# Eight PSUM slots, a second bias row spread by TensorE, a reordered attention tail and an eighth expert in token order

## The chip, the cores and the metric

The kernel runs on all 8 cores of one Trainium2 chip, one batch of 256 tokens per core. Each core has a TensorE (PE in the rows; PEld is its weight load), a VectorE (DVE), a ScalarE (ACT), a GpSimd (POOL) and a SyncE (SP, which only issues transfers). The metric is the device time in microseconds of the slowest core, so a core that is early in an execution counts for nothing. Unless another core is named, rows are of core 6, the slowest of the profiled execution.

## The reference

One block of an adaptive-layernorm transformer: twelve layers of linear attention (no softmax), then a mixture of eight gated experts of which each token keeps two.

```python
mod = (silu(c) @ wmod).reshape(B, 6, 1, 128); sa, ca, ga, sb, cb, gb = mod   # gates kept at |g| >= 0.25
h = layernorm(x) * (1 + ca) + sa
y = h
for i in range(12):                          # 16 heads of 8
    q, k, v = split(y @ Wqkv[i].T + bqkv[i])
    y = (q @ k^T / sqrt(8)) @ v @ Wproj[i].T + bproj[i] + y
x = x + ga * y
h = layernorm(x) * (1 + cb) + sb
score = softmax(h @ Wg.T); comb = the two largest scores, divided by their sum, zero elsewhere
for e in range(8):
    a, b = split(h @ W1[e].T + b1[e])         # 256 + 256 columns
    out += (a * sigmoid(b) @ Wo.T + bo) * comb[:, e]
x = x + gb * out
```

## The kernel before

**Attention.** There is no softmax, so a layer is carried as 128x128 matrices: `t` and `u` (what the layer does to the input and to its second moments), `k`, `gv`, `q`, `gq`, the masked product `m` and the products `s` and `gs`. TensorE makes each of them in a PSUM bank, VectorE or ScalarE copies it to SBUF with its bias, and the next product reads the copy. Layers follow each other strictly; one layer has about 3.15 us of TensorE work, nearly without gaps. The k and v biases reach all 128 partitions in `bkv_sb`. Layer 0's row is loaded alone into `bkv_rows` (one partition, the rest zero) and added by a product with ones; layers 1, 2 to 3, 4 to 7 and 8 to 11 are loaded by `load_biases` on SyncE's queue, each row repeated for 128 partitions by the transfer. In layer 0 VectorE's `copy_k(1)` and GpSimd's `gv_bias` of layer 1 wait for the first of these loads (`bkv_first_in`).

**Between attention and experts.** The `attn` products give the new x twice (once for ScalarE's squares, once for VectorE's copy `xc1`). VectorE makes `rstd_diag`, TensorE turns the normalised x (`turned_z`), VectorE reads it into `h_hi`, `h_t` and `h_lo` (the matmul operands are split into a rounded and a remaining part). Meanwhile TensorE writes the biases of the first six units into their banks (`bias(n)`).

**Router and experts.** TensorE makes the logits; VectorE runs a chain of about a dozen small instructions on 128x16 tiles (`largest`, `below`, `equal`, `over`, `order`, `score`, `order_top`, `kept`), whose last result `kept` every gate needs. A unit is one expert for one tile of 128 tokens (t is 0 or 1): three products of 512 columns into one PSUM bank (`hidden_high`, `hidden_low`), a sigmoid on ScalarE, and `gate(n)` on VectorE, which writes `gm`. GpSimd adds the `gm` of the experts into `acc`, one 128x256 addition per expert and tile, each behind the one before. Seven experts are 14 units on six banks; a unit n of 6 or more needs the gate of unit n-6. Its bias comes from TensorE, or from ScalarE's copy of `b1_wide` for the units in `BY_ACT`. The eighth expert (`TURNED`) is computed the other way round, hidden columns on partitions (`turned_part`, `sig_turned`, `gm_turned`, `turned_product`), and joins the output through `base`.

**The end.** TensorE turns `acc` and the last expert's `gm` into one bank per tile, ScalarE copies it (`acc_t`), TensorE multiplies by `wo_gain`, VectorE makes `out_sb`, and the two tiles are stored. `wo_gain`, `bo_gain` (the output weights and bias times the gate gb) and `x1` (the residual) are GpSimd's. Every engine runs its own list in the written order; semaphores alone order them.

## Time and profile before

| what | us |
|---|---|
| median of 3 timed runs | 72.48 (71.9 to 72.57) |
| the profiled execution | 71.68 |
| its span, first to last instruction, slowest core (6) | 70.0 |
| spans of the other seven cores | 68.5 to 69.2 |
| TensorE busy in core 6 | 65.1 (93%) |
| GpSimd busy in core 6 | 42.0 (60%) |

The profiled execution's time is 1.7 us more than its longest span, and 0.8 us under the median of the timed runs. The granted TensorE clock was 0.998 or more on every core, 2.4 GHz. The busy shares are means over stages that differ: the stage says what counts. In the rows a number in front is the start in us from the first instruction, the next the duration in us; "x2" counts the instructions merged in a row (a 32-bit product is two), and a bracket is the idle time of the engine before it and what ended that.

### The profile page before, as it was taken

Reading aid. Unit: us, or ns where it says so; the run is one execution under the profiler, and the core shown is the slowest. Engines: PE = TensorE matmul, PEld = TensorE weight load, DVE = VectorE, ACT = ScalarE, POOL = GpSimd, SP = SyncE. Lnnn points to the kernel's source line nnn. Section 1 sums busy time; section 2 is a strip of 40 time slices with the busy share of each in tenths; the row PEclk is TensorE's granted clock in tenths of the full one; section 3 lists DMA queues with packets and bytes.
Section 4 is the critical chain, followed back from the end, with each engine's and each line's share of the span. In section 5 each row is a group of like instructions: output and inputs, shape, how many; then the busy total and the mean of one; then the engine's idle time right before and its main releaser. Section 6 shows DMA issues by size and latency. Waiting matters only on the chain.

```text
span 70.0 us, 1485 instructions; the slowest of 8 cores (68.5 to 70.0 us)
## 1 busy us (share of the span) xinstructions
PE 65.1 (93%) x458; PEld 59.5 (85%) x458; DVE 43.0 (61%) x163; ACT 37.6 (54%) x119; POOL 42.0 (60%) x78
## 2 busy tenths in 40 slices
PE   4999999399999999999999999999999999999950
PEld 4999999399999999999999999978968748879940
DVE  0074670555472728686857758772677798799460
ACT  0653324425243354768685945684851789877400
POOL 6336000796968273999999998399005139996000
PEclk9999999999999999999999999999999999999999
DMA  0988999999999999979820000000000000000002
GB/s 0 225 140 226 162 88 322 407 312 298 319 290 342 313 345 309 337 226 344 317 65 0 0 0 0 9 0 0 0 0 0 5 0 0 0 0 0 9 0 75
DMA packets 5274, 9.59 MB, mean 137 GB/s; under 512 B 1409, under 2 KB 2562, under 8 KB 5010
## 3 DMA queue, kind: packets, MB, share of 16 engines
q1 hardware_dynamic: 4832, 9.29, 46.2%
q10 hardware_dynamic: 434, 0.21, 1.1%
q8 instruction: 4, 0.07, 0.3%
q14 instruction: 4, 0.03, 0.1%
HBM read 9.36 MB, written 0.13 MB: 136 GB/s over the span
## 4 chain that ended last, share of the span: by engine, by line
PE 71%; DMA 13%; DVE 5%; SPq 3%; issue 2%; POOL 1%; ACT 1%; DVEq 0%; POOLq 0%; ACTq 0%
PE bank L330 69%; DMA bkv_sb<-b_kv 13%; PE bank L333 2%; SPq L173 1%; DVE out_sb L1023 1%; POOL gv_bias L252 1%; ACT bank L712 1%; DVE gm L941 1%; SPq L180 1%; SPq L179 1%; DVE base L1017 1%; SPq L178 1%; DVE gv L775 0%; DVE largest L955 0%; DVE order_top L973 0%
## 5 line engine op out<-in xcount | busy, mean ns | idle before, releaser
L252 POOL TENSOR_SCALAR gv_bias<-bkv_sb,g_col 128x128 f32<-128x128 f32 x11 | 6.7, 605 | 6.2 <-DMA bkv_sb<-b_kv 6.2
L768 DVE SCALAR_TENSOR_TENSOR k<-bkv_sb,bank 128x128 f32<-128x128 f32 x11 | 3.2, 289 | 10.9 <-PE bank L330 8.9
L656 ACT ACTIVATE s<-bank 128x128 f32<-128x128 f32 x12 | 3.3, 278 | 10.5 <-PE bank L330 10.4
L256 POOL TENSOR_SCALAR gq_bias<-ones_g,bq_left 128x128 f32<-128x128 f32 x9 | 5.4, 602 | 4.3 <-ACT bq_left_mean L643 4.3
L259 POOL TENSOR_SCALAR u_bias<-ones_g,beta 128x128 f32<-128x128 f32 x10 | 7.6, 761 | 0.0
L330 PE MATMUL bank<-w_sb,tu 128*128 128x128 f32 x44 | 6.9, 275 | 0.0
L330 PE MATMUL bank<-tu,w_sb 128*128 128x128 f32 x42 | 6.8, 279 | 0.0
L941 DVE SCALAR_TENSOR_TENSOR gm<-bank,kept,sig 128x256 f32<-128x256 f32 x14 | 6.2, 477 | 0.7 <-ACT sig L700 0.6
L330 PE MATMUL bank<-w_sb 128*128 128x256 f32 x22 | 6.6, 381 | 0.0
L330 PE MATMUL bank<-gv,k 128*128 128x128 f32 x24 | 5.5, 310 | 1.2 <-DVE gv L775 1.1
L635 ACT ACTIVATE w_ahead<-bank 128x256 f32<-128x256 f32 x11 | 4.2, 384 | 3.6 <-PE bank L330 3.6
L330 PEld LDWEIGHTS bank<-w_sb,tu 128*128 128x128 f32 x44 | 6.0, 192 | 0.1
L330 PE MATMUL bank<-w_hi,h_hi 128*128 128x512 f32 x14 | 5.9, 422 | 0.2 <-ACT bank L712 0.2
L700 ACT ACTIVATE sig<-bank 128x256 f32<-128x256 f32 x14 | 5.1, 380 | 1.4 <-PE bank L330 1.3
L330 PEld LDWEIGHTS bank<-tu,w_sb 128*128 128x128 f32 x42 | 5.7, 192 | 0.1
L324 POOL TENSOR_TENSOR acc<-acc,gm 128x256 f32<-128x256 f32 x8 | 5.7, 749 | 0.0
L330 PE MATMUL bank<-w_lo,h_hi 128*128 128x512 f32 x14 | 5.6, 396 | 0.0
L330 PE MATMUL bank<-w_hi,h_lo 128*128 128x512 f32 x14 | 5.5, 402 | 0.0
L330 PE MATMUL bank<-ones 128*128 128x128 f32 x20 | 4.4, 400 | 1.0 <-POOL ones L214 1.0
L286 POOL TENSOR_TENSOR w_lo<-w_sb,w_hi 128x512 fp32r<-128x512 f32 x4 | 5.1, 1270 | 0.0
L862 DVE TENSOR_TENSOR m<-bank,head_mask 128x128 f32<-128x128 f32 x12 | 3.5, 292 | 2.5 <-PE bank L330 2.4
L648 ACT ACTIVATE w_hi<-w_sb 128x512 fp32r<-128x512 f32 x8 | 5.0, 625 | 0.0
(204 smaller groups left out, 184.7 us busy)
## 6 DMA issues: line engine op xcount, KB each, us to landing
w_sb<-w_layer SPq DMA_DIRECT2D x11, 320.0 KB, 10.2
w_sb<-w_t SPq DMA_DIRECT2D x2, 1024.0 KB, 14.9
bkv_sb<-b_kv SPq DMA_DIRECT2D x2, 512.0 KB, 10.3
b_wide<-b_sel SPq DMA_DIRECT2D x1, 1024.0 KB, 12.6
bkv_sb<-b_kv SPq DMA_DIRECT2D x1, 256.0 KB, 10.0
wmod_sb<-wmod_rest SPq DMA_DIRECT2D x1, 256.0 KB, 17.0
w_sb<-w_layer SPq DMA_DIRECT2D x1, 192.0 KB, 3.8
c_mod_sb<-c_mod ACTq DMA_DIRECT2D x1, 128.5 KB, 3.0
```

Of the source, the lines that this page charges most:

```text
L252: nc.gpsimd.tensor_scalar(gv_bias[:, layer, :], bkv_sb[:, layer, SECOND], g_col[:], None, ALU.mult).then_inc(S["gv_bias_ready"], 1)
L256: nc.gpsimd.tensor_scalar(gq_bias[:, layer, :], ones_g[:], bq_left[:, layer:layer + 1], None, ALU.mult).then_inc(S["gq_bias_ready"], 1)
L259: nc.gpsimd.tensor_scalar(u_bias[:, layer, :], ones_g[:], beta[:, layer:layer + 1], None, ALU.mult).then_inc(S["u_bias_ready"], 1)
L286: nc.gpsimd.tensor_tensor(w1_lo[:, e, :], w1_sb[:, e, :], f32(w1_hi[:, e, :]), ALU.subtract).then_inc(S["low_by_pool"], 1)
L324: nc.gpsimd.tensor_tensor(acc[:, t], before, gm[:, e, t], ALU.add).then_inc(S["acc_step"], 1)
L330: return nc.tensor.matmul(dst, lhs_t, rhs, start=start, stop=stop, skip_group_check=True)
L635: nc.scalar.activation(w_ahead[:, layer % AHEAD, :], spare_bank[:, BOTH], ACT.Copy).then_inc(S["ahead_ready"], 1)
L648: nc.scalar.activation(w1_hi[:, e, :], w1_sb[:, e, :], ACT.Copy).then_inc(S["w1_rounded"], 1)
L656: nc.scalar.activation(s[:], s_bank[:, FIRST], ACT.Copy).then_inc(S["s_ready"], 1)
L700: nc.scalar.activation(sig[:, n % SLOTS, :], unit_slots[:, n % SLOTS, H:H1], ACT.Sigmoid).then_inc(S["sig_ready"], 1)
L862: nc.vector.tensor_tensor(m[:], m_bank[:, FIRST], head_mask[:], ALU.mult).then_inc(S["m_ready"], 1)
L941: nc.vector.scalar_tensor_tensor(out=gm[:, e, t, :], in0=unit_slots[:, n % SLOTS, 0:H], scalar=kept[:, t, e:e + 1], in1=sig[:, n % SLOTS, ...
```

## The change

- **Bias row of layer 1.** Its repeated load leaves SyncE's queue. `bkv_rows` holds the rows of layers 0 and 1 in one partition; TensorE multiplies ones by the second (`rows_bank`, 256 columns), ScalarE copies the result to `bkv_sb` (`bkv_first_ready`). One of the two `keep_warm` products ahead of it goes (`UNTIL_W`).
- **Layer 11.** ScalarE instead of VectorE makes `q`, and makes the copies of the gb row there instead of in layer 10. The rounding of `b1_hi` goes from ScalarE to GpSimd.
- **GpSimd.** The products with the gb row wait for `h_lo`.
- **Ahead of the router.** TensorE writes biases 0 and 2 only before the turned products, the others between them, and 5 and 3 behind the first units' high parts.
- **Experts.** Eight slots, so units 6 and 7 wait for no gate; all eight experts are units (16), and the turned products, `base` and their waits go. GpSimd's sum has two more additions. The bias is written by ScalarE three units ahead (`AHEAD_BY`).

```diff
-WARM_UP, UNTIL_W = 8, 2
+WARM_UP, UNTIL_W = 8, 1
+AHEAD_BY = 3
-    TURNED = E - 1
-    UNITS = TURNED * NT
-    BY_ACT = (6, 7, 9, 10, 11, 13)
+    UNITS = E * NT
+    BY_ACT = (8, 9, 10, 11, 13, 15)
-        SLOTS = 6
+        SLOTS = 8
+        acc_banks, main_banks = bank[:, 2:4], bank[:, 4:6]
+        def slot(n):
+            return bank[:, (n + 2) % SLOTS, :]
...
-            load_biases(1, 2, "bkv_first_in")
...
+                if layer == 5:
+                    pool.wait_ge(S["b1_sel_in"], 16)
+                    nc.gpsimd.tensor_copy(b1_hi[:], b1_raw).then_inc(S["b1_rounded"], 1)
...
+            pool.wait_ge(S["h_lo_ready"], NT)
             pool.wait_ge(S["gb_step"], 2)
             nc.gpsimd.tensor_tensor(gb_row, sign2[:, SECOND], size2[:, SECOND], ALU.mult).then_inc(S["gb_ready"], 1)
...
-            for e in range(1, TURNED - 1):
+            for e in range(1, E - 1):
...
             keep_warm(q_bank, UNTIL_W)
+            pe.wait_ge(S["bkv_rows_in"], 16)
+            mm(rows_bank[:, BOTH], ones[:], bkv_rows[:, 2 * P:4 * P]).then_inc(S["rows_mm"], 1)
...
+                elif n > 5:
+                    if n == 7:
+                        pe.wait_ge(S["route"], 4)
                     bias(n)
...
+            act.wait_ge(S["rows_mm"], 1)
+            nc.scalar.activation(bkv_sb[:, 1, :], rows_bank[:, BOTH], ACT.Copy).then_inc(S["bkv_first_ready"], 1)
...
+                if layer == LAST:
+                    act.wait_ge(S["q_done"], L)
+                    act.wait_ge(S["bq_ready"], 2 * LAST)
+                    nc.scalar.activation(q[:], q_bank[:, FIRST], ACT.Identity,
+                                         bias=bq_left_mean[:, LAST:L]).then_inc(S["q_ready"], 1)
...
-                nc.vector.scalar_tensor_tensor(out=out_sb[:, t, :], in0=main_banks[:, t, FIRST], scalar=inv[:, t:t + 1],
-                                               in1=base[:, t, :], op0=ALU.mult, op1=ALU.add).then_inc(S["out_ready"], 1)
+                nc.vector.scalar_tensor_tensor(out=out_sb[:, t, :], in0=main_banks[:, t, FIRST], scalar=inv[:, t:t + 1],
+                                               in1=x1_bo[:, t, :], op0=ALU.mult, op1=ALU.add).then_inc(S["out_ready"], 1)
```

TensorE behind the attention products and up to the logits, before. `b_parts,sel_r` is a unit's bias, `rstd_diag,xc` the turned x, `w_hi,h_hi` and `w_lo,h_hi` a unit's high parts, `wg_sb,h_t` a logit product:

```order
L330 MATMUL bank<-b_parts,sel_r 128x512 [waits b1_ready,sel_ready]
L330 MATMUL bank<-b_parts,sel_r 128x512 x2
L330 MATMUL bank<-b_parts,sel_r 128x512 [waits xc1_ready]
L330 MATMUL bank<-rstd_diag,xc 128x128 [waits diag_scaled] x2
L330 MATMUL bank<-b_parts,sel_r 128x512 [waits mod2_copied]
L330 MATMUL bank<-b_parts,sel_r 128x512
L330 MATMUL bank<-w_hi,h_hi 128x512 [waits h_hi_ready,low_by_dve,low_by_pool]
L330 MATMUL bank<-w_lo,h_hi 128x512
L330 MATMUL bank<-w_hi,h_hi 128x512 [waits h_hi_ready]
L330 MATMUL bank<-w_lo,h_hi 128x512
L330 MATMUL bank<-wg_sb,h_t 128x8 [waits small_in,h_ready]
L330 MATMUL bank<-wg_sb,h_t 128x8
```

and after:

```order
L329 MATMUL bank<-b_parts,sel_r 128x512 [waits b1_ready,sel_ready]
L329 MATMUL bank<-b_parts,sel_r 128x512
L329 MATMUL bank<-rstd_diag,xc 128x128 [waits diag_scaled]
L329 MATMUL bank<-b_parts,sel_r 128x512
L329 MATMUL bank<-rstd_diag,xc 128x128 [waits diag_scaled]
L329 MATMUL bank<-b_parts,sel_r 128x512 [waits xc1_ready]
L329 MATMUL bank<-w_hi,h_hi 128x512 [waits h_hi_ready,low_by_dve,low_by_pool]
L329 MATMUL bank<-w_lo,h_hi 128x512
L329 MATMUL bank<-b_parts,sel_r 128x512 [waits mod2_copied]
L329 MATMUL bank<-w_hi,h_hi 128x512 [waits h_hi_ready]
L329 MATMUL bank<-w_lo,h_hi 128x512
L329 MATMUL bank<-b_parts,sel_r 128x512
```

The turned products stand behind two and three biases instead of four, and two biases now stand between the first units' high parts and the logits.

GpSimd from the gb row to its end, before (`sign`, `size` and `gates` make the gate, `bo_gain` and `wo_gain` multiply by it, `x` is the residual, `acc` the sum of experts):

```order
L300 TENSOR_SCALAR sign<-raw_gates 128x128 [waits gb_copied]
L302 TENSOR_SCALAR size<-gate_size 128x128
L305 TENSOR_TENSOR gates<-sign,size 128x128 [waits gb_step]
L308 TENSOR_TENSOR bo_gain<-bo_sb,gates 128x128 [waits small_in,gb_ready]
L310 TENSOR_TENSOR wo_gain<-wo_sb,gates 128x128 x2
L315 TENSOR_SCALAR x<-xc 128x128 [waits h_lo_ready]
L315 TENSOR_SCALAR x<-xc 128x128
L324 TENSOR_TENSOR acc<-gm 128x256 [waits gm_ready] x2
L324 TENSOR_TENSOR acc<-acc,gm 128x256 [waits acc_step,gm_ready] x8
```

and after:

```order
L298 TENSOR_SCALAR sign<-raw_gates 128x128 [waits gb_copied]
L300 TENSOR_SCALAR size<-gate_size 128x128
L304 TENSOR_TENSOR gates<-sign,size 128x128 [waits gb_step,h_lo_ready]
L307 TENSOR_TENSOR bo_gain<-bo_sb,gates 128x128 [waits small_in,gb_ready]
L309 TENSOR_TENSOR wo_gain<-wo_sb,gates 128x128 x2
L314 TENSOR_SCALAR x<-xc 128x128 [waits h_lo_ready]
L314 TENSOR_SCALAR x<-xc 128x128
L323 TENSOR_TENSOR acc<-gm 128x256 [waits gm_ready] x2
L323 TENSOR_TENSOR acc<-acc,gm 128x256 [waits acc_step,gm_ready] x10
```

`gates`, `bo_gain` and the two `wo_gain` now wait for `h_lo` as `x` does, and the sum has ten instead of eight additions behind its first two.

TensorE's last instructions before (`ident,acc` and `ident,gm` turn the sum and the last units, `wo_gain,gm_turned` is the eighth expert's output, `wo_gain,acc_t` the others'):

```order
L333 MATMUL bank<-ident,gm 128x128 x2
L333 MATMUL bank<-ident,acc 128x128 [waits gm_ready]
L333 MATMUL bank<-ident,acc 128x128
L333 MATMUL bank<-ident,gm 128x128 x2
L330 MATMUL bank<-wo_gain,gm_turned 128x128 [waits gm_turned_ready,sig_turned_ready,wo_gain_ready]
L330 MATMUL bank<-wo_gain,gm_turned 128x128
L330 MATMUL bank<-wo_gain,gm_turned 128x128 [waits gm_turned_ready]
L330 MATMUL bank<-wo_gain,gm_turned 128x128
L330 MATMUL bank<-wo_gain,acc_t 128x128 [waits acc_t_ready]
L330 MATMUL bank<-wo_gain,acc_t 128x128
L330 MATMUL bank<-wo_gain,acc_t 128x128 [waits acc_t_ready]
L330 MATMUL bank<-wo_gain,acc_t 128x128
```

and after:

```order
L332 MATMUL bank<-ident,acc 128x128 [waits acc_step]
L332 MATMUL bank<-ident,acc 128x128
L332 MATMUL bank<-ident,acc 128x128 [waits acc_step]
L332 MATMUL bank<-ident,acc 128x128
L332 MATMUL bank<-ident,gm 128x128 [waits gm_ready]
L332 MATMUL bank<-ident,gm 128x128
L332 MATMUL bank<-ident,gm 128x128 [waits gm_ready]
L332 MATMUL bank<-ident,gm 128x128
L329 MATMUL bank<-wo_gain,acc_t 128x128 [waits acc_t_ready,wo_gain_ready]
L329 MATMUL bank<-wo_gain,acc_t 128x128
L329 MATMUL bank<-wo_gain,acc_t 128x128 [waits acc_t_ready]
L329 MATMUL bank<-wo_gain,acc_t 128x128
```

The eighth expert's products are gone, each turn of `acc` waits for its tile's last addition, and the turns of `gm` stand behind both.

## Rows read from the trace of the kernel before

**Rows 1.** Span and mean granted TensorE clock of core 0, the second slowest.

```profile
core 0: 69.2 us, clock 1.000
```

**Rows 2.** The chain that ended last, core 6: start us, us, what.

```profile
3.12 9.17 DMA bkv_sb<-b_kv
```

**Rows 3.** Timeline of core 6, layer 0 into layer 1: start us, us, engine, line.

```profile
7.29 0.39 PE L330 MATMUL bank<-bkv_rows,plus_inv 128*128 128x128 f32 x2
...
8.97 0.43 PE L330 MATMUL bank<-gv,k 128*128 128x128 f32 x2
...
12.31 0.29 DVE L768 SCALAR_TENSOR_TENSOR k<-bkv_sb,bank 128x128 f32<-128x128 f32 x1 [2.00 <-DMA bkv_sb<-b_kv]
...
13.65 0.46 PE L330 MATMUL bank<-gv,k 128*128 128x128 f32 x2 [1.12 <-DVE gv L775]
```

**Rows 4.** The same stretch on core 0.

```profile
9.46 0.43 PE L330 MATMUL bank<-gv,k 128*128 128x128 f32 x2
...
12.11 0.29 DVE L768 SCALAR_TENSOR_TENSOR k<-bkv_sb,bank 128x128 f32<-128x128 f32 x1 [1.31 <-PE bank L330]
...
12.87 0.47 PE L330 MATMUL bank<-gv,k 128*128 128x128 f32 x2
```

**Rows 5.** Timeline of core 6, VectorE in the router.

```profile
53.45 0.25 DVE L955 MAX8 largest<-bank 128x8 f32<-128x8 f32 x2 [0.32 <-PE bank L330]
...
54.17 0.18 DVE L964 TENSOR_TENSOR equal<-equal,rank 128x16 f32<-128x16 f32 x1
...
54.58 0.18 DVE L966 SCALAR_TENSOR_TENSOR order<-over,equal 128x16 f32<-128x16 f32 x1 [0.23 <-DVE equal L964]
...
55.71 2.05 DVE L941 SCALAR_TENSOR_TENSOR gm<-bank,kept,sig 128x256 f32<-128x256 f32 x5
```

**Rows 6.** Timeline of core 6, the sum of the experts on GpSimd.

```profile
57.06 1.44 POOL L324 TENSOR_TENSOR acc<-gm 128x256 f32<-128x256 f32 x2 [2.64 <-DVE gm L941]
...
58.46 5.66 POOL L324 TENSOR_TENSOR acc<-acc,gm 128x256 f32<-128x256 f32 x8
```

**Rows 7.** Timeline of core 6, the last instructions.

```profile
64.66 0.38 PE L333 MATMUL bank<-ident,acc 128*128 128x128 f32 x2
...
65.30 0.82 ACT L722 ACTIVATE acc_t<-bank 128x256 f32<-128x256 f32 x2 [0.61 <-PE bank L333]
...
66.43 1.06 PE L330 MATMUL bank<-wo_gain,acc_t 128*128 128x128 f32 x8
...
67.22 0.71 DVE L1023 SCALAR_TENSOR_TENSOR out_sb<-bank,inv,base 128x128 f32<-128x128 f32 x2
```

**Rows 8.** Timeline of core 6, GpSimd ahead of its bias tile of layer 6.

```profile
27.29 0.60 POOL L256 TENSOR_SCALAR gq_bias<-ones_g,bq_left 128x128 f32<-128x128 f32 x1 [1.44 <-ACT bq_left_mean L643]
```

**Rows 9.** Timeline of core 6, from attention to the router, TensorE and VectorE.

```profile
49.72 1.17 PE L330 MATMUL bank<-b_parts,sel_r 128*128 128x512 f32 x4
...
50.54 0.29 DVE L913 TENSOR_SCALAR rstd_diag<-ident,rstd 128x128 f32<-128x128 f32 x1
50.73 0.64 PE L330 MATMUL bank<-rstd_diag,xc 128*128 128x128 f32 x4
```

**Rows 10.** Timeline of core 6, TensorE: first products of units 2 and 4.

```profile
53.82 0.39 PE L330 MATMUL bank<-w_hi,h_hi 128*128 128x512 f32 x1
...
55.22 0.39 PE L330 MATMUL bank<-w_hi,h_hi 128*128 128x512 f32 x1
```

**Rows 11.** Timeline of core 6, GpSimd between layer 11 and the experts.

```profile
47.07 0.46 POOL L305 TENSOR_TENSOR gates<-sign,size 128x128 f32<-128x128 f32 x1
...
48.02 0.86 POOL L310 TENSOR_TENSOR wo_gain<-wo_sb,gates 128x128 f32<-128x128 f32 x2
...
53.23 1.20 POOL L315 TENSOR_SCALAR x<-xc 128x128 f32<-128x128 f32 x2 [4.35 <-DVE h_lo L924]
```

**Rows 12.** Timeline of core 6, two VectorE products of 128x128 from SBUF.

```profile
44.54 0.29 DVE L812 SCALAR_TENSOR_TENSOR ga_diag<-ident,gates 128x128 f32<-128x128 f32 x1
...
62.02 0.81 DVE L1004 SCALAR_TENSOR_TENSOR x_bo<-bo_gain,bo_share,x 128x128 f32<-128x128 f32 x1
```

More of the change, by code:

```diff
@@ L93, in adaln_attention_moe @@
         w_ahead = sb("w_ahead", [P, AHEAD, 2 * P])
-        bkv_sb, bkv_rows = sb("bkv_sb", [P, L, 2 * P]), sb("bkv_rows", [P, 2 * P])
+        bkv_sb, bkv_rows = sb("bkv_sb", [P, L, 2 * P]), sb("bkv_rows", [P, 4 * P])
         bcol_sb = sb("bcol_sb", [P, 2, L])
@@ L201, in _ @@
                 sp.dma_start(dst, src).then_inc(S["small_in"], 16)
-            sp.dma_start(b1_wide[:], b1_sel[3:TURNED, 0:H1].partition_broadcast(P)).then_inc(S["b1_wide_in"], 16)
-            with nc.allow_non_contiguous_dma(reason="a row of 512 biases turned into columns"):
-                sp.dma_start(b1_cols[:], b1_sel[TURNED, 0:H1].rearrange("(j p) -> p j", p=P)
-                             ).then_inc(S["b1_cols_in"], 16)
+            sp.dma_start(b1_wide[:], b1_sel[4:E, 0:H1].partition_broadcast(P)).then_inc(S["b1_wide_in"], 16)
             out_v = out.rearrange("(p t) c -> t p c", t=NT)
@@ L510, in _ @@
             bias(2)
-            bias(4)
-            pe.wait_ge(S["xc1_ready"], 1)
-            bias(1)
             for t in range(NT):
@@ L518, in _ @@
                 mm(turned_z[t], xc1[:, t, FIRST], rstd_diag[:, t, :]).then_inc(S["z_turned"], 1)
-            pe.wait_ge(S["mod2_copied"], 1)
-            bias(5)
-            bias(3)
+                if t == 0:
+                    bias(4)
+            pe.wait_ge(S["xc1_ready"], NT)
+            bias(1)
             def hidden_high(n):
@@ L537, in _ @@
             hidden_high(0)
+            pe.wait_ge(S["mod2_copied"], 1)
+            bias(5)
             pe.wait_ge(S["h_hi_ready"], 2)
             hidden_high(1)
+            bias(3)
             pe.wait_ge(S["h_ready"], 2)
@@ L555, in _ @@
                 hidden_low(n)
[L558 to L564 removed]
+            for t in range(NT):
+                pe.wait_ge(S["acc_step"], (E - 3) * NT + t + 1)
                 for j in range(NJ):
                     turn(acc_banks[:, t, tokens(j)], acc[:, t, tokens(j)], start=(j == 0), stop=False)
[L568 to L578 removed]
             for t in range(NT):
                 pe.wait_ge(S["gm_ready"], UNITS - 1 + t)
[L581 to L585 removed]
+                for j in range(NJ):
+                    last = turn(acc_banks[:, t, tokens(j)], gm[:, E - 1, t, tokens(j)], start=False)
+                last.then_inc(S["acc_turned"], 1)
             pe.wait_ge(S["wo_gain_ready"], 1 + NJ)
[L588 to L593 removed]
             for t in range(NT):
@@ L606, in _ @@
             act.wait_ge(S["rows_cleared"], 1)
-            act.dma_start(bkv_rows[0:1, :], b_kv[0:1]).then_inc(S["bkv_rows_in"], 16)
+            act.dma_start(bkv_rows[0:1, :], b_kv[0:2].rearrange("(o l) c -> o (l c)", o=1)).then_inc(S["bkv_rows_in"], 16)
             act.wait_ge(S["neg_half_built"], 1)
@@ L674, in _ @@
                     nc.scalar.activation(gate_size[:, FIRST], ga_bank[:, FIRST], ACT.Abs).then_inc(S["ga_copied"], 1)
-                if layer == 4:
-                    act.wait_ge(S["b1_sel_in"], 16)
-                    nc.scalar.activation(b1_hi[:], b1_raw, ACT.Copy).then_inc(S["b1_rounded"], 1)
                 if 5 <= layer < 5 + E // 2:
@@ L870, in _ @@
                                                    op0=ALU.mult, op1=ALU.add).then_inc(S["u_ready"], 1)
-                else:
+                elif layer < LAST:
                     dve.wait_ge(S["q_done"], layer + 1)
@@ L980, in _ @@
             after_noted()
-            for n in range(SLOTS):
+            for n in range(6):
                 gate(n)
@@ L984, in _ @@
             noted(nc.vector.tensor_reduce(two[:], kept[:], AX.X, ALU.add))
-            gate(SLOTS)
+            gate(6)
             after_noted()
@@ L988, in _ @@
                                                  op0=ALU.mult, op1=ALU.add))
-            gate(SLOTS + 1)
+            gate(7)
             after_noted()
             noted(nc.vector.reciprocal(inv[:], denom[:]))
-            gate(SLOTS + 2)
+            gate(8)
             after_noted()
             noted(nc.vector.tensor_tensor(bo_share[:], two[:], inv[:], ALU.mult))
-            noted(nc.vector.tensor_tensor(turned_share[:], kept[:, :, TURNED], inv[:], ALU.mult))
-            gate(SLOTS + 3)
+            gate(9)
             after_noted()
@@ L999, in _ @@
             dve.wait_ge(S["x1_ready"], NT)
-            for n in range(SLOTS + 4, UNITS):
+            for n in range(10, UNITS):
                 gate(n)
```

109 lines of the change are left out of this document (29 added, 80 removed).

## The prediction

> **What bounds the kernel now.** I read the spans of the cores first, because the slowest sets the time. The profiled execution took 71.68 us, its slowest core (6) 70.0, and the next, core 0, 69.2 [rows 1]; the other six ended between 68.5 and 69.2. So whatever is peculiar to core 6 is worth at most 0.8 us to the metric unless the other cores have it too. The chain of waits of core 6 opens with a transfer of 9.17 us, the bias row of layer 1 [rows 2]. The timeline shows what hangs on it: VectorE's `k` of layer 1 starts at 12.31, released by that transfer, and the next product of layer 1 at 13.65, which is 4.68 us after layer 0's at 8.97 [rows 3]. On core 0 the same `k` is released by TensorE, not by a transfer, and the two products stand 12.87 - 9.46 = 3.41 us apart [rows 4]. The seven others have 3.41 to 3.68 there, core 0's rows standing for them; core 6 alone pays 4.68 - 3.41 = 1.27 us.
>
> From there to the attention's end all cores run the same TensorE chain. The end of the kernel is another stage. VectorE's gates start at 55.71 behind the router [rows 5]; GpSimd's additions start 1.35 us later, at 57.06, run back to back and end at 58.46 + 5.66 = 64.12 [rows 6]; the turns of that sum start at 64.66, and the last output is made at 67.22 + 0.71 = 67.93 [rows 7]. In that stage TensorE, ScalarE and GpSimd are all within half a us of being last, so I cost the change on each.
>
> **The bias row of layer 1.** The load goes; layer 1 gets its row from a product and a ScalarE copy. TensorE's cost ahead of layer 0 is nil: a product of 256 columns replaces one of the two of 128 that only keep it busy, plus 128 columns. ScalarE's copy stands between two instructions that wait for others. On core 6 the gap becomes 3.41, a gain of 1.27; on the others nothing, since there the row was not last [rows 4]. What replaces it is the load of both rows into one partition, which TensorE now needs earlier: its first use of `bkv_rows` was at 7.29 without a wait [rows 3], the new one stands, by my estimate from the products between them, 1.6 us ahead of it. I cost that at nothing, as the row was issued with the earliest transfers, and keep 1.6 us as the bound. The transfers queued behind the removed load come a little earlier; nothing waits for them on the path.
>
> **Layer 11 and the rounding.** `q` on ScalarE starts when TensorE has it, as on VectorE, and the next step of that layer is `s`, which waits for both `q` and `m`; VectorE is free sooner for `wp_wide`, but `s` is needed by the same product. I take 0, with 0.1 either way. Rounding `b1_hi` on GpSimd is hidden in its wait of 1.44 us ahead of layer 6's tile [rows 8]; beyond that length it would push the tile.
>
> **Ahead of the router.** Before, the first turned product started at 50.73 behind four biases that began at 49.72 [rows 9]. A 512-column product takes 0.233 us (six from 53.82 to 55.22) [rows 10]. With two biases in front, the turn starts about 0.45 earlier, and VectorE reads it at 50.85, when it is done with the second `rstd_diag` at 50.54 + 0.29 [rows 9]; that is 0.38 sooner than before, and `h_lo` comes 0.38 sooner. The second turn waits for that same `rstd_diag` and gains nothing. Two biases that stood earlier now stand between the high parts and the logits, 2 x 0.233 = 0.47, so TensorE is the later one there: logits, and `largest`, come 0.10 sooner, at 53.35.
>
> **GpSimd in the router.** This is the term that I think decides. GpSimd used to do `gates`, `bo_gain` and `wo_gain` during layer 11's end (47.07 to 48.88) and only the two `x` in the router, 53.23 to 54.43 [rows 11]. Now all of them wait for `h_lo`, so from 53.23 - 0.38 = 52.85 on it runs 0.46 + 0.46 + 0.86 + 1.20 = 2.98 us without a pause, to 55.83: the whole of the router. What that does to VectorE is in the trace. A 128x128 product of two SBUF tiles takes 0.29 us with GpSimd idle, and 0.81 while GpSimd adds [rows 12]: it ends just behind the end of the addition that was running. In the router `equal` (two SBUF inputs) overlaps the second `x`; `order` follows 0.41 us behind its start instead of the 0.2 of such pairs, at 54.58, just behind the end of `x` at 54.43 [rows 5, 11]. Five instructions of the router take two SBUF inputs: `equal`, `order`, `score` and twice `kept`. If each ends with the GpSimd instruction that it meets, `equal` ends at 54.35, `order` at 54.75, `score` with the first `x` at 55.35, the first `kept` with the second `x` at 55.95, and the gates start at 56.20. If none is held up they start at 53.35 + (55.71 - 53.45) - 0.2 = 55.41. I take 56.20, 0.49 later than before, because the trace shows the effect on the very instructions [rows 5].
>
> On this the Trainium skill has a rule (SBUF — State Buffer, section "SBUF: two separate sides"): VectorE with two SBUF inputs and a GpSimd instruction that reads SBUF take a shared pair of ports by an exclusive lock for a whole instruction, and the loser blocks. By it the gates start at 56.2, without it at 55.4.
>
> **The experts.** TensorE: 14 units from the third on are 42 products and 4 biases, 46 x 0.233 = 10.7 us from about 53.65 to 64.4; the two waits for ScalarE's biases at units 6 and 7 go. The last sigmoid and gate follow by about 65.0, or 65.8 if the gate stands behind a residual instruction of 0.81 [rows 12]. GpSimd: ten additions took 64.12 - 57.06 = 7.06, so twelve take 8.47 [rows 6]. They start 1.35 behind the gates as before: 56.20 + 1.35 + 8.47 = 66.02. So the sum on GpSimd is last, and the turns of the second tile start at 66.1.
>
> **The end.** Four turns later the first copy starts, 0.64 behind as before (64.66 to 65.30), at 66.75; half of 0.82 later the output products, 1.06 for both tiles, then half of 0.71: 66.75 + 0.41 + 0.06 + 1.06 + 0.35 = 68.63 [rows 7]. Before, the output products waited for the eighth expert's own; that is gone, and it is in this sum. 68.63 - 67.93 = 0.70 later on every core.
>
> **Sum.** Core 6: 70.0 - 1.27 + 0.70 = 69.4. Core 0: 69.2 + 0.70 = 69.9, and it becomes the slowest. So the profiled 71.68 becomes 71.6, a change of -0.1. The median of the timed runs lies 0.8 above the profiled execution; I put the same difference on it: 72.4.
>
> **Rivals.** First, that GpSimd does not hold up the router. Then the gates start at 55.41 and the sum ends at 65.2; the last gate becomes the later one, and by the same tail the output ends near 67.85, 0.1 sooner than before. The slowest core is then 69.1, which is -0.9: 71.6. For it: the tiles are 16 columns wide and may slip through; against it: `order` at 54.58 [rows 5]. Second, the slower one: the sum on GpSimd is the bound, and what the bias row gives back is not there to pay for it. It decides where the row's landing costs the slowest core of a timed run less than 0.7; seven of eight cores lost nothing to it here. Then the 0.7 stands whole, 73.2, and if GpSimd wins at each boundary until its six instructions are through at 55.83, the gates start near 56.9 and the time is 73.9. Third, that the load does more harm in the timed runs than here: they are 0.8 above the profile, and a later landing on some core would account for it. Then the change gives back up to 1.27 + 0.8 less 0.7 = 1.4: 71.1. Fourth, that the row by TensorE does not come in time: the new product waits for `bkv_rows` and holds up all of layer 0 by up to 1.6 us: 74.0; no wait in the trace speaks for it.
>
> **How the numbers follow.** Forecast 0.45, within 71.9 to 72.9; no hold-up in the router 0.25; slower by GpSimd's sum 0.17; more given back 0.10; late row 0.03. About 1% (0.72 us) is what a measurement of this kernel can tell from no change. Faster by more: most of the second and third case, 0.32. Slower by more: 0.20. Between: 0.48. The range leaves out the late row, the worst of the sum and the best of what is given back: 71.1 to 73.4.
>
> **What would show it.** In the new trace, no core's `k` of layer 1 released by a transfer, and 3.4 us between the first two layers' products on all cores. GpSimd's `gates` to `x` between 52.9 and 55.8 on core 6's old clock, `score` and `kept` ending with them, and 2.8 instead of 2.26 us from `largest` to the first gate. GpSimd's sum without a pause, ending after the last gate, and the turns of `acc` released by it. I am wrong if the first gate stands 2.1 us behind `largest`, if the last gate is released after the sum's end, or if `bkv_rows` releases TensorE.

## The result, and the profile after

Over 20 executions each, beside each other, the median of the changed kernel was 71.98 us (71.34 to 73.45), that of the kernel before 72.34 (70.97 to 75.65). The ratio of times, changed to before, was 1.0084 with a 95% interval of 1.0046 to 1.0123: 0.84% slower. The two numbers point in opposite ways because the ratio leaves out executions over 1.5% above the fastest of their kernel, which are 15 of the 20 of the kernel before and 2 of the changed one, so that it compares with five executions of the kernel before, at its best. Forecast was no change, 72.4. The profiled execution took 71.86, 1.96 more than its longest span; before it was 71.68 and 1.7.

The spans of the cores, the shortest and the longest, stand closer together than before [rows 1]:

```profile
core 3: 69.1 us, clock 1.000
...
core 7: 69.9 us, clock 1.000
```

Core 7 is the slowest, and all rows of the changed kernel are of core 7. Its timeline from layer 0 into layer 1 (start, duration, engine, line; a bracket is idle time and what ended it):

```profile
9.72 0.43 PE L329 MATMUL bank<-gv,k 128*128 128x128 f32 x2
...
12.37 0.29 DVE L744 SCALAR_TENSOR_TENSOR k<-bkv_sb,bank 128x128 f32<-128x128 f32 x1 [1.31 <-PE bank L329]
...
13.13 0.47 PE L329 MATMUL bank<-gv,k 128*128 128x128 f32 x2
```

`k` is released by TensorE and the products stand 3.41 us apart, as on core 0 before [rows 4] and on all eight cores now. VectorE in the router, which answers to [rows 5]:

```profile
52.93 0.25 DVE L930 MAX8 largest<-bank 128x8 f32<-128x8 f32 x2 [0.67 <-PE bank L329]
...
53.66 0.18 DVE L939 TENSOR_TENSOR equal<-equal,rank 128x16 f32<-128x16 f32 x1
53.87 0.34 DVE L941 SCALAR_TENSOR_TENSOR order<-over,equal 128x16 f32<-128x16 f32 x1
...
54.56 0.16 DVE L949 TENSOR_TENSOR score<-score,sig_up 128x16 f32<-128x16 f32 x1
54.75 0.18 DVE L952 TENSOR_TENSOR kept<-order,order_top 128x16 f32<-128x16 f32 x1
54.96 0.23 DVE L954 TENSOR_TENSOR kept<-kept,score 128x16 f32<-128x16 f32 x1
55.23 0.48 DVE L916 SCALAR_TENSOR_TENSOR gm<-bank,kept,sig 128x256 f32<-128x256 f32 x1
```

and GpSimd, [rows 11] and [rows 6]:

```profile
52.35 0.45 POOL L304 TENSOR_TENSOR gates<-sign,size 128x128 f32<-128x128 f32 x1 [4.34 <-DVE h_lo L899]
...
53.30 0.88 POOL L309 TENSOR_TENSOR wo_gain<-wo_sb,gates 128x128 f32<-128x128 f32 x2
54.16 1.24 POOL L314 TENSOR_SCALAR x<-xc 128x128 f32<-128x128 f32 x2
...
56.58 1.44 POOL L323 TENSOR_TENSOR acc<-gm 128x256 f32<-128x256 f32 x2 [1.18 <-DVE gm L916]
57.98 7.08 POOL L323 TENSOR_TENSOR acc<-acc,gm 128x256 f32<-128x256 f32 x10
```

GpSimd runs under the whole router, and yet from `largest` to the first gate it takes 2.30 us, against 2.26. Only `order` (0.34) and the last `kept` (0.23) are longer than their 0.18; `score` and the first `kept` run at full speed under the two `x`. The sum starts 1.35 behind the gates and ends at 57.98 + 7.08 = 65.06. The end, [rows 7]:

```profile
64.37 0.83 DVE L978 SCALAR_TENSOR_TENSOR x_bo<-bo_gain,bo_share,x 128x128 f32<-128x128 f32 x1
64.43 0.44 PE L332 MATMUL bank<-ident,acc 128*128 128x128 f32 x2 [0.20 <-POOL acc L323]
...
65.11 0.44 PE L332 MATMUL bank<-ident,acc 128*128 128x128 f32 x2 [0.25 <-POOL acc L323]
65.13 0.47 DVE L916 SCALAR_TENSOR_TENSOR gm<-bank,kept,sig 128x256 f32<-128x256 f32 x1
65.38 0.71 PE L332 MATMUL bank<-ident,gm 128*128 128x128 f32 x4
65.80 0.71 ACT L698 ACTIVATE acc_t<-bank 128x256 f32<-128x256 f32 x2 [1.16 <-PE bank L332]
...
67.12 0.73 DVE L984 SCALAR_TENSOR_TENSOR out_sb<-bank,inv,x_bo 128x128 f32<-128x128 f32 x2 [1.52 <-PE bank L329]
```

Two things end last together. The turns of the sum wait for GpSimd at 65.11, and the last gate, whose sigmoid was ready at 64.26 + 0.39 = 64.65, stands behind an `x_bo` that GpSimd's addition stretches to 0.83 and ends at 65.60, 0.54 behind the sum.

The starts of layer 0 differ between cores and executions by up to 1 us, so I count from layer 0's product to the end of the output, in the median of the cores of a profile: before 57.66, now 58.13. Of these 0.47 us, 0.05 are lost up to `largest` (43.17 to 43.22 behind layer 0), 0.03 in the router, and the rest between the first gate and the end (12.22 to 12.62). The 0.84% are 0.60 us, and another part of them is not in the span: the time outside it, 1.68 to 1.85 in 137 executions of the kernel before (1.74 in the mean), was 1.75 to 2.89 in the 20 of the changed one, 2.05 in the mean. The two parts, 0.47 and 0.31, make more than 0.60; the starts of layer 0 are in neither, and the slowest core of an execution is set by them too.

### The profile page after: what moved, and what is told of

Same layout as the page of the kernel before. It is cut to its first block, busy times and chain, and to the rows that moved or that the text cites. A ratio compares the mean times of both kernels' runs of the same rounds, so it can differ in the third digit from the quotient of the medians.

```text
span 69.9 us, 1456 instructions; the slowest of 8 cores (69.1 to 69.9 us)
## 1 busy us (share of the span) xinstructions
PE 65.7 (94%) x446; PEld 59.3 (85%) x446; DVE 41.9 (60%) x159; ACT 37.6 (54%) x120; POOL 44.5 (64%) x81
## 4 chain that ended last, share of the span: by engine, by line
PE 90%; issue 2%; POOLq 2%; DVE 1%; ACT 1%; POOL 1%
PE bank L329 88%; POOLq L45 2%; PE bank L332 1%; DVE gm L916 1%; ACT acc_t L698 1%; ACT sig L681 1%; DVE out_sb L984 1%; POOL ones L209 0%; POOL acc L323 0%; POOLq L1026 0%
## 5 line engine op out<-in xcount | busy, mean ns | idle before, releaser
L916 DVE SCALAR_TENSOR_TENSOR gm<-bank,kept,sig 128x256 f32<-128x256 f32 x16 | 7.2, 479 | 1.5 <-ACT sig L681 1.5
L681 ACT ACTIVATE sig<-bank 128x256 f32<-128x256 f32 x16 | 5.9, 381 | 2.4 <-PE bank L329 2.3
L323 POOL TENSOR_TENSOR acc<-acc,gm 128x256 f32<-128x256 f32 x10 | 7.1, 745 | 0.0
L329 PE MATMUL bank<-w_hi,h_hi 128*128 128x512 f32 x16 | 6.4, 400 | 0.0
L329 PE MATMUL bank<-w_lo,h_hi 128*128 128x512 f32 x16 | 6.3, 396 | 0.0
L329 PE MATMUL bank<-w_hi,h_lo 128*128 128x512 f32 x16 | 6.3, 401 | 0.0
L620 ACT ACTIVATE bq_left<-bank,bcol_sb 128x1 f32<-128x1 f32 x11 | 2.9, 261 | 4.3 <-PE bank L329 3.9
```

The source lines that it names most:

```text
L323: nc.gpsimd.tensor_tensor(acc[:, t], before, gm[:, e, t], ALU.add).then_inc(S["acc_step"], 1)
L329: return nc.tensor.matmul(dst, lhs_t, rhs, start=start, stop=stop, skip_group_check=True)
L681: nc.scalar.activation(sig[:, n % SLOTS, :], slot(n)[:, H:H1], ACT.Sigmoid).then_inc(S["sig_ready"], 1)
L916: nc.vector.scalar_tensor_tensor(out=gm[:, e, t, :], in0=slot(n)[:, 0:H], scalar=kept[:, t, e:e + 1], in1=sig[:, n % SLOTS, :], op0=ALU.mu ...
```

## The experiments

Two theories at first. A: the change costs every core 0.25 at the start and 0.4 in the back stage, and gives something back only where a core's bias row is late. B: the terms of the prediction (the row free, GpSimd's hold-up in the router, its sum alone the bound). Every kernel was timed beside the kernel before on its chip; ratios are to that.

**The bias row alone, and all but the bias row.** `row_only` is the kernel before with the diff's lines on `rows_bank`, `rows_mm`, `bkv_first_ready` and `UNTIL_W`; `rest_only` the changed kernel without them.

> The kernel before with the bias-row part alone. Theory A (the whole change costs about 0.7 us on a core whose row was in time: 0.25 us at the start, where TensorE makes a product of 256 columns in the place of one of 128, and 0.4 in the back stage; it gives 1.27 us back only in an execution in which some core's row is late): from the first of the four silu products to the product of w with ones about 1.5 us against 1.25 on a core of equal pace; 3.41 us between the first two layers' products on all cores; lowest time 0.2 to 0.3 above the lowest of before, but median 0.6 to 0.9 below it, because late rows are gone, and a narrower spread. Theory B (my prediction's terms: the row costs nothing at the start, the whole loss is at the back): lowest time equal to that of before.

> The changed kernel with layer 1's bias row loaded by the transfer as before. Theory A: lowest time 0.4 to 0.5 above the lowest of before, 0.25 below the lowest of the changed kernel; one core in most executions stands 1 us or more above the others, so the median lies 0.4 above that of before, near 72.8. Theory B (everything lost lies at the back): 0.7 above before in the lowest and in the median.

`row_only`: median 71.27 (71.15 to 72.91), before 72.79 (71.06 to 74.3); ratio 0.998 (0.993 to 1.002). `rest_only`: median 72.79 (71.93 to 75.15), ratio 1.014 (1.007 to 1.020). From layer 0 to the end 57.66 and 58.10. So the whole gain is the row's, and all of the loss in the span is the rest's; A's 0.25 at the start is not there, since the lowest times differ by 0.09. The profile of `rest_only` shows the late row on its core 6, `k` released by the transfer and the products 13.90 - 9.71 = 4.19 apart:

```profile
9.71 0.43 PE L330 MATMUL bank<-gv,k 128*128 128x128 f32 x2
...
12.57 0.29 DVE L740 SCALAR_TENSOR_TENSOR k<-bkv_sb,bank 128x128 f32<-128x128 f32 x1 [1.52 <-DMA bkv_sb<-b_kv]
...
13.90 0.46 PE L330 MATMUL bank<-gv,k 128*128 128x128 f32 x2 [0.64 <-DVE gv L747]
```

In 101 of the 134 executions of the kernel before that ran beside my kernels with the granted clock above 0.95 on every core, the slowest core stood over 1 us above the median core; in the same kernel with the row by TensorE (`row_only`, `row_again` and `row_cold`) in 8 of 36, and in all kernels with the row by TensorE in 34 of 179. One late core in three of four executions was the usual case, not a peculiarity of core 6. Not every late core is the row's: other loads are late at times, as below.

**GpSimd in the router.** `gb_early` takes the new wait away; `l11_back` puts `q`, the gb copies and GpSimd's gb products back where the kernel before has them.

```diff
-            pool.wait_ge(S["h_lo_ready"], NT)
             pool.wait_ge(S["gb_step"], 2)
```

> The changed kernel without GpSimd's wait for h_lo ahead of the gb products, so that GpSimd does them in layer 11 as before and only x in the router. Theory A (GpSimd does not hold up the router, which took 2.30 us from largest to the first gate against 2.26 before): 2.26 again and the time as that of the changed kernel within 0.1 us. Theory B (each two-input instruction of VectorE ends with the GpSimd instruction it meets): the first gate 0.3 to 0.5 sooner behind largest, and the time 0.3 to 0.5 lower.

> The changed kernel with layer 11 as before (VectorE makes q, ScalarE copies the gb row in layer 10, GpSimd's gb products follow without waiting for h_lo). Without the wait alone the router took 2.07 us instead of 2.30, but a rstd_diag took 0.57 instead of 0.29 next to wo_gain, and largest came 0.29 later. Theory A (the gain of the reordering ahead of the router is there, and GpSimd's gb products eat it wherever they meet VectorE): with the products back in layer 11, largest at 43.2 behind layer 0's product and the router at 2.07, so the first gate 0.2 to 0.25 sooner than in the changed kernel; and the whole 0.2 lower. Theory B (q on ScalarE is itself worth time): largest 0.1 or more later, no gain.

`gb_early`: median 72.07 (71.73 to 78.75), ratio 1.011 (1.006 to 1.016). Router 2.07 us, but `largest` 43.51 behind layer 0; the router fits neither theory (2.26, or 0.3 to 0.5 less than 2.30). VectorE in its core 7:

```profile
49.12 0.57 DVE L887 TENSOR_SCALAR rstd_diag<-ident,rstd 128x128 f32<-128x128 f32 x1
...
53.84 0.17 DVE L940 SCALAR_TENSOR_TENSOR order<-over,equal 128x16 f32<-128x16 f32 x1
...
54.77 0.17 DVE L953 TENSOR_TENSOR kept<-kept,score 128x16 f32<-128x16 f32 x1
```

So the six instructions cost the router 2.30 - 2.07 = 0.23, not the 0.79 of the forecast; earlier, beside `rstd_diag` (0.57 instead of 0.29), they cost 0.29. `l11_back`: median 72.8 (72.14 to 74.4), ratio 1.010 (1.003 to 1.017); `largest` at 43.18 as expected, but the router 2.26, not 2.07. On its core 0, GpSimd and VectorE:

```profile
52.24 1.20 POOL L313 TENSOR_SCALAR x<-xc 128x128 f32<-128x128 f32 x2 [4.00 <-DVE h_lo L894]
...
53.53 0.18 DVE L934 TENSOR_TENSOR equal<-equal,rank 128x16 f32<-128x16 f32 x1
...
53.93 0.17 DVE L936 SCALAR_TENSOR_TENSOR order<-over,equal 128x16 f32<-128x16 f32 x1 [0.23 <-DVE equal L934]
```

The pause of 0.23 ahead of `order`, which I had taken in [rows 5] as proof of a hold-up by `x`, is there although `x` ended at 53.44, before `equal` began; in `gb_early` `x` and `equal` stand just so and there is no pause. It is not GpSimd's. It goes with `q` and the gb copies: in all ten profiles of kernels in which VectorE makes `q` of layer 11 it is 0.23 on every core, and in all ten with `q` and those copies on ScalarE 0.03. So the 0.03 that the changed kernel lost in the router is two things, 0.20 won by that move and 0.23 lost to GpSimd. Why the move takes the pause away stays open.

**The end.** `tail_order` turns sum and last unit tile by tile; `xbo_late` puts the two `x_bo` behind the last gate; `tail_both` does both.

```diff
             for t in range(NT):
                 pe.wait_ge(S["acc_step"], (E - 3) * NT + t + 1)
...
-            for t in range(NT):
                 pe.wait_ge(S["gm_ready"], UNITS - 1 + t)
...
                 gate(n)
-                if n >= UNITS - 4 and n % 2 == 0:
-                    t = (n - UNITS + 4) // 2
+            for t in range(NT):
```

> The changed kernel with TensorE's turns ordered by tile (sum and last unit of the first tile, then of the second) instead of both sums first. Theory A (two things end last together: GpSimd's sum at 65.05 and the last gate at 65.60, which stands behind a residual instruction of 0.83): the first tile's copy starts 0.5 to 0.8 sooner, but the second tile's waits for the last gate, so the end moves by 0.1 us at most. Theory B (GpSimd's sum alone is the bound): the end moves by 0.4 us.

> The changed kernel with VectorE's two residual instructions x_bo moved behind the last gate. In the changed kernel the last of them takes 0.83 us next to GpSimd's addition and the last gate stands behind it; with the turns in the order of the changed kernel (both sums, then both last units) the first copy waits for GpSimd's sum of the second tile in any case. Theory A (two bounds that end together, neither alone): first gate to the end of the output 12.62 becomes 12.5 to 12.6. Theory B (the last gate alone is the bound): 12.1 to 12.2.

> The changed kernel with both: turns ordered by tile and the residual instructions behind the last gate. Turns by tile alone gave 12.43 from the first gate to the end of the output, against 12.62. Theory A (two bounds): 12.0 to 12.1, as the last gate ends at about 9.9 behind the first and GpSimd's sum at 9.82; so the span from layer 0 to the end is at or under that of the kernel before, 57.6. Theory B (GpSimd's sum alone): no further gain over 12.43.

From the first gate to the end: 12.43, 12.53 and 12.03, where the changed kernel has 12.62. Together they gain 0.59, one by one 0.19 and 0.09: two bounds, each hiding the other (theory A, though the first gained more than the 0.1 I expected). ScalarE in `tail_order` shows the first copy free and the second still behind the last gate:

```profile
64.15 0.38 ACT L697 ACTIVATE acc_t<-bank 128x256 f32<-128x256 f32 x1 [0.48 <-PE bank L332]
65.16 0.38 ACT L697 ACTIVATE acc_t<-bank 128x256 f32<-128x256 f32 x1 [0.63 <-PE bank L332]
```

Times: 71.71 (71.32 to 73.61), ratio 1.007 (1.002 to 1.012); 72.09 (71.71 to 72.84), 1.008 (1.001 to 1.014); 72.07 (71.17 to 72.26), 1.002 (0.994 to 1.009). On this second chip another transfer came late on some cores, layer 1's weights. TensorE of core 5 in `xbo_late`:

```profile
11.48 0.67 PE L329 MATMUL bank<-w_sb 128*128 128x256 f32 x2 [0.80 <-DMA w_sb<-w_layer]
```

**All of it mended.** `best` is `l11_back` with `tail_both`, and TensorE turns the units of expert 6 too, so that GpSimd does ten additions.

```diff
-            for e in range(1, E - 1):
+            for e in range(1, E - 2):
...
+                pe.wait_ge(S["gm_ready"], UNITS - 3 + t)
+                for j in range(NJ):
+                    turn(acc_banks[:, t, tokens(j)], gm[:, E - 2, t, tokens(j)], start=False, stop=False)
```

> The changed kernel with layer 11 as before, the turns by tile, the residual instructions behind the last gate, and TensorE adding one more expert's units in its turns, so that GpSimd does ten additions instead of twelve. Theory A: the first gate 45.3 behind layer 0's product, 11.6 to 11.8 from it to the end of the output, 56.9 to 57.1 in all against 57.66 before and 58.13 after; timed 70.6 to 70.9, one per cent or more below the changed kernel and 0.5 per cent below the lowest runs of before. Theory B (TensorE's unit products are the bound of the back stage): first gate to the end stays near 12.2.

From layer 0 to the end 57.45, from the first gate 12.02: GpSimd's sum ended 1.4 us sooner and gained nothing over `tail_both`, as the last gate was then the bound (theory B of this run for the tail). Timed, 72.17 (71.27 to 74.96), ratio 1.002 (0.994 to 1.011): the shorter span did not appear in the time. Side by side on one chip:

> The changed kernel once more, on the chip of the next three, so that they can be compared. By the spans so far it needs 58.13 us from layer 0's product to the end of the output on a core whose transfers are in time, the kernel before 57.66; so its lowest time should be 0.4 to 0.5 above the lowest of before, and its median near or below that of before, because no core waits for the bias row.

> The kernel before with the bias-row part alone, beside the whole change on one chip. Theory A (the rest of the change only costs): 0.4 to 0.6 below the changed kernel in the median, as 57.66 is below 58.13; the lowest time within 0.1 of that of before. Theory B (the difference between them was the chip's): equal to the changed kernel within 0.2.

> The mended back stage (57.45 from layer 0's product to the end, against 58.13 of the changed kernel and 57.66 of the bias row alone) beside both on one chip. Theory A (that stretch and the late transfers set the time): 0.7 below the changed kernel, 0.2 below the bias row alone. Theory B (other things of an execution outweigh 0.2 us): not to be told from the bias row alone.

> The bias-row part alone, with neither of the two products that only keep TensorE busy ahead of the row's product. Theory A (the row's 256-column product costs something at the start, since TensorE is last there on the cores where its first products run at the slower pace): layer 0's product 0.1 to 0.25 sooner in the mean of the cores than in the bias row alone (9.48), the time 0.1 lower. Theory B (those products keep TensorE's pace up, so it is slower without them): layer 0's product later on some cores.

| kernel | median (range) | ratio to before (95%) | outside the span |
|---|---|---|---|
| `after_again` | 73.04 (72.25 to 74.41) | 1.018 (1.011 to 1.025) | 1.75 to 2.97 |
| `row_again` | 71.83 (71.23 to 73.22) | 1.002 (0.998 to 1.007) | 1.68 to 1.79 |
| `best_again` | 72.08 (71.63 to 79.06) | 1.008 (1.003 to 1.013) | 1.68 to 2.61 |
| `row_cold` (`UNTIL_W` 0) | 71.57 (71.37 to 73.06) | 0.999 (0.995 to 1.003) | 1.67 to 1.77 |

The bias row alone beats the whole change, by 1.2 us in the median where 0.4 to 0.6 were expected, and the lowest time of `after_again` stands 1.2 above that of the kernel before, not 0.4 to 0.5. `row_cold` is not told from the bias row alone (layer 0's product at 9.50 in the mean, against 9.48: no gain). `best` loses outside the span what it gains inside, and was not told from the bias row alone.

**The time outside the span.** The only transfers that any trace shows behind a core's last instruction are of code: the instructions themselves, which are fetched in blocks while the program runs. The queue of the large blocks (q8) in the kernel before (core 6), then in the changed one (core 7): packets, MB, share:

```profile
q8 instruction: 4, 0.07, 0.3%
```

```profile
q8 instruction: 3, 0.05, 0.3%
```

The fourth block came at 64.5 to 66.2 us in the kernel before, on all eight cores; in the changed kernel none of the eight shows it. In `best` core 7 shows it at 71.0, behind the end of its span of 69.3 (queues in the stretch from 69.3 to 72):

```profile
q8 instruction: 1, 0.02, 2.3%
```

Theory C: TensorE's list of instructions is shorter, its last block is asked for at the very end, and the end waits for it. A 32-bit product is four instructions (two loads, two products in the rows), so the length can be moved by the products that only warm TensorE up. `after_pad` and `best_pad` have sixteen of 64 columns for eight of 128 (32 more instructions); `before_cut`, `after_cut` and `best_cut` four of 256 and no `UNTIL_W` (24, 20 and 20 fewer); `after_fewer` three of 128 (20 fewer).

```diff
-WARM_UP, UNTIL_W = 8, 1
+WARM_UP, UNTIL_W = 4, 0
-                    mm(dst[:, FIRST], ones[:], ones[:])
+                    mm(dst[:, BOTH], ones[:], ones_two[:])
```

> The changed kernel with its eight warm-up products of 128 columns split into sixteen of 64, so that TensorE's list is 32 instructions longer with the same work. In the executions so far the time outside the span is 1.67 to 1.85 us in all executions of the kernel before and of the bias row alone, and 1.67 to 2.99 in the changed kernel and its variants; and in the traces a transfer of code (queue q8) lies at 65 us in the first two and is not there before the end in the changed one. Theory C (TensorE's list is 25 instructions shorter in the changed kernel, so its last transfer of code comes only behind the end and is waited for there): a fourth transfer of code at 64 us or earlier on all cores, time outside the span 1.7 to 1.85 in every execution, median 0.25 to 0.3 below the changed kernel. Theory D (the time outside has another cause): no change in it.

> The mended back stage (57.45 from layer 0's product to the end) with the same sixteen warm-up products. Theory C: time outside the span 1.7 to 1.85, where it was 2.0 to 2.5 in the mean; lowest time 70.8 to 71.0 and below both kernels. Theory D: 2.0 to 2.5 stays, lowest 71.3 to 71.6.

> The kernel before with four warm-up products of 256 columns in the place of eight of 128, and without the two that keep TensorE busy behind the silu products: TensorE's list is 24 instructions shorter, about as long as in the changed kernel, and the rest is as before. Theory C: three transfers of code in the span and the time outside it 1.9 to 2.3 in many executions, where the kernel before has 1.67 to 1.85 in all. Theory D: 1.7 to 1.85.

> The changed kernel with four warm-up products of 256 columns in the place of eight of 128, and without the one that keeps TensorE busy, which in the kernel before left the start as it was (layer 0's product at 9.14 in the mean). Lengthening TensorE's list brought the time outside the span back to 1.72 to 1.82, but with a start 4 us later; shortening that of the kernel before to the length of the changed one left it at 1.67 to 1.77. In traces of variants of the changed kernel a transfer of code (q8) lies at 70 to 71 us, just behind the span, on some cores. Theory C2 (such a transfer at the very end, asked for when TensorE's list has about this length, ends behind the rest and sets the time): with a list 20 instructions shorter it is not asked for, the time outside is 1.7 to 1.85 in all executions, and the lowest time is 0.4 to 0.5 above that of before. Theory D (something else in the changed kernel): 1.9 to 2.9 stays in half of the executions.

> The mended back stage with the same shorter warm-up list. Theory C2: time outside the span 1.7 to 1.85, lowest time 70.7 to 71.0, 0.2 below that of before, and the median 0.6 to 0.9 below it. Theory D: time outside 2.0 to 2.5, lowest 71.3 to 71.7.

> The changed kernel with three warm-up products instead of eight and nothing else, so TensorE's list is 20 instructions shorter, as in the run that brought the time outside the span down to 1.67 to 1.80; but its tile of ones and the width of its products stay. Theory C2 (the length of the list decides): time outside the span 1.65 to 1.85 in all executions. Theory D2 (it was the wider products or the larger tile of ones): 1.75 to 2.9 as in the changed kernel. The start may be later, since TensorE is idle before the silu products: up to 0.7 in the span, which concerns neither theory.

| kernel | median (range) | ratio to before (95%) | outside the span | executions |
|---|---|---|---|---|
| `after_pad` | 76.07 (75.89 to 76.32) | 1.057 (1.052 to 1.063) | 1.72 to 1.82 | 6 |
| `best_pad` | 75.40 (75.22 to 75.47) | 1.047 (1.041 to 1.053) | 1.67 to 1.77 | 6 |
| `before_cut` | 72.46 (71.57 to 74.22) | 1.006 (0.999 to 1.013) | 1.67 to 1.77 | 12 |
| `after_cut` | 71.52 (71.22 to 72.28) | 1.002 (0.997 to 1.006) | 1.67 to 1.80 | 12 |
| `best_cut` | 70.83 (70.66 to 73.02) | 0.993 (0.989 to 0.997) | 1.67 to 1.79 | 12 |
| `after_fewer` | 73.73 (73.01 to 80.74) | 1.026 (1.018 to 1.035) | 1.69 to 1.79 | 6 |

`after_pad` and `best_pad` ran 4 us late for a reason of their own: a warm-up product of 64 columns took as long as one of 128.

```profile
1.05 7.09 PE L329 MATMUL bank<-ones 128*128 128x64 f32 x32 [1.05 <-POOL ones L209]
```

`after_fewer` is slow from its start: layer 0's product came at 10.55 in the mean, 1.3 later than in the changed kernel.

In all 42 executions of the changed kernel or `best` with a longer or shorter list the time outside is 1.67 to 1.82, and `after_fewer` edits nothing but the list. The q8 blocks follow that list: four on every core of both padded kernels, the last at 64.9 to 66.6, and three on every core of the shortened ones. Fifteen cores in the profiles of `best`, `best_again`, `gb_early`, `l11_back`, `rest_only` and `tail_both`, whose lists are within about ten instructions of the changed kernel's, show a block that begins 1.0 to 2.1 us behind the core's last instruction; no core of the kernel before, of the bias row alone or of a padded or shortened kernel shows one.

So the length of the list is the likely cause, but it is not shown. The padded and shortened kernels ran on three chips on which no run of the changed kernel or of its other variants is on record, so that the chip is not ruled out. `before_cut`, with three blocks and a list about as long as that of the changed kernel, should have had the loss by theory C and did not. The changed kernel itself had 1.96 and 2.01 outside in its two profiles and no late block in either. And in `best` the late block took 2.3% of 16 x 2.7 us, 1.0 us, so it landed 72.0 us behind the core's first instruction, while the whole execution took 71.68: that the end waits for its landing, as theory C has it, does not fit. The mechanism stays open.

By the Trainium skill (Runtime: NRT & Kernel Launch, section "Instruction fetch mechanics") an engine's instructions are fetched in blocks of 16 KiB and crossing to the next is mostly hidden; the rows agree on the size (0.07 MB in four), and whether a crossing at the end is what costs 0.3 us in the mean and up to 1.2 here, no run shows.

`best_cut` beats the kernel before: by 0.7% at its best (0.3 to 1.1% by the interval), and by 1.5 us in the median (72.33). On its core 2 the last gate ends at 64.89 and the output at 66.97:

```profile
64.41 0.48 DVE L914 SCALAR_TENSOR_TENSOR gm<-bank,kept,sig 128x256 f32<-128x256 f32 x1 [0.22 <-ACT sig L678]
64.81 0.61 DVE L975 SCALAR_TENSOR_TENSOR x_bo<-bo_gain,bo_share,x 128x128 f32<-128x128 f32 x2
...
66.62 0.35 DVE L981 SCALAR_TENSOR_TENSOR out_sb<-bank,inv,x_bo 128x128 f32<-128x128 f32 x1 [0.22 <-PE bank L329]
```

## Why the prediction was wrong, point by point

- **What the bias row gives back** failed, as a sum. The mechanism was right (1.27 on a late core, 3.41 on all cores afterwards). But I set it against the loss as it fell in one profiled execution, 1.27 on one core against 0.70 on all, and called that no change. Against executions with no late core it gives nothing back, and the measured ratio is the loss alone, which was my second rival (0.17); against all executions it gives more than the loss, which was my third (0.10). Both were true of different executions, and the traces of one could not say so. That the median, 71.98, lies within the 71.9 to 72.9 of the forecast is luck: a larger gain and a loss of other parts than I named happened to meet there.
- **GpSimd in the router**, the term I thought decisive, failed: 0.03 for 0.59 between `largest` and the first gate. Two instructions of five were stretched, by 0.21 in their rows and 0.23 in the chain where I had 0.79, and the row that I took as proof [rows 5] had another cause (`l11_back`). The rule of the Trainium skill that I drew on (SBUF — State Buffer, section "SBUF: two separate sides") would have held up each of the five until the GpSimd instruction that it met had ended. `order` was: it ended at 53.87 + 0.34 = 54.21, just behind `wo_gain` at 53.30 + 0.88 = 54.18. But `score` and the last `kept` ran inside an `x` and did not wait for its end (0.16 and 0.23), and `equal` and the first `kept`, on the change from one GpSimd instruction to the next, lost nothing. Where both engines' instructions are longer it fits better: the second `x_bo`, with two SBUF tiles, met an addition that had just begun and took 0.83, while the first fell on the change from one addition to the next and took 0.34.
- **Layer 11**, at 0 with 0.1 either way, was mis-sized: the move of `q` and the gb copies took a pause of 0.20 out of the router, and so hid most of GpSimd's 0.23.
- **Ahead of the router**: `h_lo` was sooner by 0.30 (0.38 forecast), but `largest` 0.05 later, not 0.10 sooner. TensorE has the same six biases, two turns and four high parts ahead of the logits in either order, and works through them without a pause in the rows: from 49.72 [rows 9] to 52.90 before, from 49.20 to 52.39 now, 3.18 and 3.19 us. The logit products, before (core 6) and now, and the first biases now:

```profile
52.90 0.51 PE L330 MATMUL bank<-wg_sb,h_t 128*128 128x8 f32 x4
```

```profile
49.20 0.71 PE L329 MATMUL bank<-b_parts,sel_r 128*128 128x512 f32 x2
...
52.39 0.51 PE L329 MATMUL bank<-wg_sb,h_t 128*128 128x8 f32 x4
```

- **The sum** was right: 1.35 behind the gates, 8.48 long (8.47 forecast).
- **The end** was short by 0.18: from the sum's end to the output's 67.85 - 65.06 = 2.79, not 2.61, because the last gate ended 0.54 behind the sum. I had the `x_bo` of 0.81 before that gate in the text and then let the sum alone be last, since the 0.79 in the router had put the sum too late. My first rival, with the gate last, had 67.85 - 55.41 = 12.44 from the first gate to the output; it took 12.62.
- **The time outside the span**, which I carried over unchanged, failed: 0.3 us more, of which the cause is likely but not shown. So 0.70 per core came out as 0.47 in the span and 0.3 beside it; that they sum to nearly the same is chance.
- **The bias row's cost at the start** at nothing: not told from it. Layer 0's product stood at 9.02 before and 9.29 in the changed kernel in the mean of the cores, but at 9.30 in `rest_only`, which has no such product; the lowest times of `row_only` and before are 0.09 apart. `bkv_rows` held TensorE up on one core of eight, core 3, for 0.14 us, a small part of my fourth rival's 1.6.

## What to carry to other kernels

Read more than one execution before setting a gain on one core against a loss on all: how often a core is late decides, and a comparison of the best executions shows only the loss. Where two chains end together, price them together, because mending one alone shows a fraction of the gain. Compare the time outside the span too: it is part of the metric, and it grew here by 0.3 us where the back stage lost 0.4. Before one row is taken as proof of a hold-up, look for the same row in a kernel without the suspect.

## What the runs showed of the hardware

The time outside the span went with the length of TensorE's list: 1.67 to 1.82 us where the list was lengthened or shortened, up to 2.99 in the changed kernel and its variants of about the same length; but `before_cut`, about as long, had 1.67 to 1.77. At the start, a TensorE product of 64 columns took 7.09 / 32 = 0.22 us a pass, as long as one of 128 (3.78 / 16 = 0.24 in the changed kernel, ends included), so that the same warm-up work in halves took nearly twice as long. GpSimd beside VectorE stretched 128x128 instructions by 0.3 to 0.5 us, but only two of five 128x16 ones, by 0.05 and 0.16. A pause of 0.23 us between two small VectorE instructions was there on every core of ten profiles and away in the ten others, in which ScalarE instead of VectorE makes `q` of layer 11; no run shows why.
